# Causal attention on one core: projections, values and output projections as pairs of 64-column tiles

**Trace summary.** How to read it: one execution, slowest core, us unless ns; L and a number is a source line. 1 busy time by engine, 2 the same in 40 slices (tenths; PEclk the granted TensorE clock), 3 DMA queues, 4 the chain that set the end, 5 groups by cost and what they waited for, 6 DMA issues and landing times.

```text
span 1679.0 us, 29147 instructions
## 1 busy us (share of the span) xinstructions
PE 1655.4 (99%) x9922; PEld 1044.8 (62%) x9922; DVE 1327.1 (79%) x2761; ACT 1002.7 (60%) x2013; POOL 887.6 (53%) x685
## 2 busy tenths in 40 slices
PE   9999999999999999999999999998999999999998
PEld 6566656655665566556655665664666767666767
DVE  5477777777777777777777777775999999999997
ACT  3256666656666566656656665664676566666662
POOL 2133333334333334333334333333899999999995
PEclk9999999999999999999999999999999999999999
DMA  8000000000000000000000000010000000000000
GB/s 179 26 1 1 1 1 2 1 1 1 1 1 1 1 1 1 1 1 1 1 1 1 1 2 1 1 26 1 1 1 7 7 1 7 1 7 7 1 7 13
DMA packets 30036, 13.55 MB, mean 8 GB/s; under 512 B 17066, under 2 KB 29380, under 8 KB 29892
## 3 DMA queue, kind: packets, MB, share of 16 engines
q1 hardware_dynamic: 29892, 11.70, 3.1%
HBM read 9.60 MB, written 2.10 MB: 7 GB/s over the span
## 4 chain that ended last, share of the span: by engine, by line
PE 91%; DVE 6%; issue 1%; ACT 1%; SPq 0%; DMA 0%; POOL 0%; DVEq 0%; ACTq 0%
PE pair L928 16%; PE flip L945 16%; PE accum L966 11%; PE pair L2653 8%; PE misc L893 7%; PE misc L1012 4%; PE flip L2678 4%; PE flip L2666 4%; PE misc L906 3%; PE flip L2718 3%; PE accum L990 3%; PE pair L856 2%; PE accum L2678 2%; PE accum L2666 2%; PE accum L994 2%
## 5 line engine op out<-in xcount | busy, mean ns | idle before, releaser
L381 POOL TENSOR_SCALAR probs<-probs,recip 128x256 f32<-128x256 f32 (+5 forms) x448 | 332.6, 757 | 698.4 <-DVE recip L614 698.4
L455 ACT ACTIVATE probs<-pair,neg_max 128x768 f32<-128x768 f32 (+5 forms) x448 | 332.3, 750 | 210.1 <-DVE neg_max L596 210.1
L596 DVE TENSOR_REDUCE neg_max<-pair 128x1 f32<-128x768 f32 (+7 forms) x512 | 372.7, 754 | 32.2 <-PE pair L928 9.7
L945 PEld LDWEIGHTS flip<-ident,probs 128*128 128x128 f32 x2048 | 228.2, 141 | 143.4 <-issue 68.9
L928 PE MATMUL pair<-qk_sb 64*128 64x512 f32 (+3 forms) x1536 | 292.4, 505 | 5.1 <-ACT probs_last L455 3.5
L945 PE MATMUL flip<-ident,probs 128*128 128x128 f32 x2048 | 280.3, 277 | 1.8 <-ACT slots L417 1.8
L417 ACT ACTIVATE slots<-flip 128x512 f32<-128x512 f32 x320 | 183.8, 595 | 161.4 <-PE flip L945 161.4
L587 DVE TENSOR_TENSOR pair<-pair,mask 128x128 f32<-128x128 f32 x512 | 137.0, 292 | 80.0 <-PE pair L928 80.0
L966 PE MATMUL accum<-slots,v_sb 128*64 128x512 f32 (+3 forms) x1024 | 194.3, 521 | 3.5 <-ACT slots L417 3.5
L1502 POOL TENSOR_TENSOR prod<-xnT,qs 128x1024 f32<-128x1024 f32 (+3 forms) x32 | 180.2, 5637 | 6.8 <-DVE xnT L2195 4.8
L2653 PE MATMUL pair<-slow_sb,h_T 128*128 128x512 f32 x384 | 181.8, 598 | 0.0
(11 more groups left out here) (216 smaller groups left out, 2571.7 us busy)
## 6 DMA issues: line engine op xcount, KB each, us to landing
out<-x SPq DMA_DIRECT2D x8, 256.0 KB, 2.3
x<-in_L_attn_x SPq DMA_DIRECT2D x3, 512.0 KB, 5.7
slow_sb<-in_L_attn_w_slow SPq DMA_DIRECT2D x3, 512.0 KB, 8.3
w_qk<-in_L_attn_qkv_w SPq DMA_DIRECT2D x2, 512.0 KB, 7.2
xn<-in_L_ffn_W SPq DMA_DIRECT2D x1, 1024.0 KB
x<-in_L_attn_x SPq DMA_DIRECT2D x2, 256.0 KB, 3.2
w_v<-in_L_attn_qkv_w SPq DMA_DIRECT2D x1, 512.0 KB, 7.5
bv_bc<-in_L_attn_qkv_b SPq DMA_DIRECT2D x1, 512.0 KB, 7.5
```

Of the source, the lines that this page charges most:

```text
L381: pool.tensor_scalar(part, part, recip[:, u % 2, row, h:h + 1], 0.0, ALU.mult, ALU.add).then_inc(scaled, 1)
L455: act.activation(dst, pair[h][:, lo:hi], ACT.Exp, bias=neg_max[:, u % 2, row, h:h + 1], accum_out=row_sum[:, u % 2, row, h:h + 1]).then_in ...
L596: dve.tensor_reduce(out=neg_max[:, u % 2, row, h:h + 1], in_=pair[h][:, lo:hi], axis=AX.X, op=ALU.max, negate=True).then_inc(max_ready, 1)
L945: last = pe.transpose(flips[bank][:, P * k:P * (k + 1)], src[:, P * k:P * (k + 1)], ident[:])
```

**Old kernel.**

| | before |
|---|---|
| median of 3 runs | 1680.71 us (1679.3 to 1680.73) |
| profiled execution: time / span | 1680.76 us / 1679.0 us |
| TensorE matmul busy | 1655.4 us (99%), 9922 instructions |
| TensorE weight load busy | 1044.8 us (62%), 9922 instructions |
| VectorE busy | 1327.1 us (79%) |
| ScalarE busy | 1002.7 us (60%) |
| share of TensorE in the chain that ended last | 91% |
| granted TensorE clock (mean) | 0.998 |

**Computes.**

```python
xn = layernorm(x)
qkv = einsum('bse,ehd->bshd', xn, qkv_w) + qkv_b
q, k, v = split(qkv, 3, axis=-1)
logits = einsum('bqhd,bkhd->bhqk', q, k) / sqrt(64)
logits = where(tril, logits, large_negative)
probs = softmax(logits)
attn = einsum('bhqk,bkhd->bqhd', probs, v)
x = x + einsum('bqhd,hde->bqe', attn, out_w) + out_b + ffn(xn)
# then a second layer: fast-weight attention, and a mixture of experts
```

**Patch.** Each product of `project`, `project_values` and `join` is written as two products of 64 columns of the weights each, which write partitions 0 to 63 and 64 to 127 of `misc`. Order, waits and semaphores stay.

```diff
+HALVES = slice(0, 64), slice(64, 128)
 ...
-                pe.matmul(misc[:], lhsT=w_qk[:, c, P * n:P * (n + 1)], rhs=xnT[:, u // PAIRS, 512 * half:512 * (half + 1)],
-                          start=True, stop=True).then_inc(misc_made, 1)
+                for part in HALVES:
+                    last = pe.matmul(misc[part, :], lhsT=w_qk[:, c, P * n + part.start:P * n + part.stop],
+                                     rhs=xnT[:, u // PAIRS, 512 * half:512 * (half + 1)], start=True, stop=True)
+                last.then_inc(misc_made, 1)
 ...
                 for r in range(2):
-                    last = pe.matmul(misc[:, 256 * r:256 * (r + 1)], lhsT=xnT[:, b, P * (2 * c + r):P * (2 * c + r + 1)],
-                                     rhs=w_v[:, P * n:P * (n + 2)], start=True, stop=True)
+                    at = P * (2 * c + r)
+                    for part in HALVES:
+                        last = pe.matmul(misc[part, 256 * r:256 * (r + 1)], lhsT=xnT[:, b, at + part.start:at + part.stop],
+                                         rhs=w_v[:, P * n:P * (n + 2)], start=True, stop=True)
                 last.then_inc(misc_made, 1)
 ...
                 for r in range(GB):
                     at = P * ROW_ORDER[g].index(r)
-                    last = pe.matmul(misc[:, P * r:P * (r + 1)], lhsT=att_T[:, g, at:at + P], rhs=outw_sb[:, u % PAIRS, :],
-                                     start=True, stop=True)
+                    for part in HALVES:
+                        last = pe.matmul(misc[part, P * r:P * (r + 1)], lhsT=att_T[:, g, at + part.start:at + part.stop],
+                                         rhs=outw_sb[:, u % PAIRS, :], start=True, stop=True)
                 last.then_inc(misc_made, 1)
```

**Predicted.** TensorE was taken to bound the kernel; per unit 1.25 + 0.20 - 0.10 - 0.20 = 1.15 us, over 32 units about 35 us of loss, gave 1715 us, range 1690 to 1745 us.

**After the run.** New time over old: 1.0225, so slower.

The change makes the kernel slower: 1718.05 us (1715.55 to 1718.89, 4 runs) against 1680.01 us (1679.25 to 1680.73, 4 runs); the ratio is 1.0225, 95% interval 1.0211 to 1.0239, 38.0 us by the medians.

The account below looks back on a forecast made before the run.

Parts of the forecast that it names:

- TensorE bounds, and what is added reaches the end: Whole kernel: TensorE is busy 99% of the span, with 91% of the chain of waits; added work reaches the end nearly in full.
- Two halves stream side by side, so the products cost the same: Changed products: a pair of 64-column tiles streams at about the pace of one full product, 1.87 us for two pairs.
- Leaving a group of pairs for transposes costs 0.15 us: Five groups per unit between transposes: each pays 0.15 us at its exit, with the entry 1.25 us in all.
- Entering from transposes costs some 0.10 us: Transposes ahead of pairs: entry costs about 0.10 us, probably less than the 0.20 us from a full projection.
- Two groups ahead of scores pay the entry alone: Two groups per unit ahead of scores: entry only, 0.20 us in all, as they changed shape behind them already.
- The projection ahead of the weighing pays 0.10 us at its entry and saves 0.20 us: Projection before the products with the values: pays 0.10 us earlier, saves the 0.20 us entry into the weighing.
- Narrower weight loads win 0.1 us in each output projection: Two output projections per unit: narrower weight loads may win some 0.1 us each, 0.20 us in the sum.

**Why the prediction was right.**

The forecast of 1715 us met 1718.05 us (its own sum, 32 x 1.15 us, is 36.8 us and not the 35 us that it rounded to), and its mechanism is the main cause of the measured outcome: TensorE was full, and the change made it pass more often between the full 128 x 128 array and 64-column tiles, which costs it about 1.2 us in each of the 32 units, 38.0 us in all. Point by point:

- *TensorE bounds, and what is added reaches the end.* Right: TensorE's busy time rose by 38.9 us and the span by 36.6 us; no other engine's busy time moved by more than 4 us.
- *Two halves stream side by side, so the products cost the same.* Right: projections, values and output projections are busy for 277.5 us after, 274.2 us before, with twice the instructions. With the second half of every pair left out the kernel still took 1715.8 us.
- *Leaving a group of pairs for transposes costs 0.15 us.* Right for the group's own row: a projection between transposes went from 0.86 to 1.01 us. The four transposes behind it, ahead of scores, also rose, from 0.53 to 0.58 us, which the forecast did not have.
- *Entering from transposes costs some 0.10 us.* Near: eight transposes ahead of pairs rose from 0.93 and 0.94 us to 1.02 us, so 0.08 to 0.09 us. It is no fixed price: with pairs in three of the eight groups alone, eight transposes that follow a whole group and precede pairs took 0.97 us, 0.03 us more than before. This miss and the transposes' 0.05 us of the step before offset each other, which is luck: the parts of a unit that hold the changed groups and their transposes grew by 1.22 us, forecast 1.15 us.
- *Two groups ahead of scores pay the entry alone.* For the values this step missed in size: the first half of the values with its transposes grew by 0.15 us, not 0.10 us. Leaving pairs of columns for the scores' pairs of rows is a passing too, dearer by 0.06 us than from the full array (1.02 against 0.96 us).
- *The projection ahead of the weighing pays 0.10 us at its entry and saves 0.20 us.* Right: its transposes rose from 0.94 to 1.02 us, the projection fell from 1.06 to 0.91 us, and the products with the values behind it from 1.35 to 1.30 us, so the 0.20 us are there in full. With pairs only there and in the two groups ahead of scores the kernel took 1678.8 us (ratio 0.9991, interval 0.9982 to 1.0000): pairs where the neighbour behind has another shape anyway cost nothing in sum, as the saving at the weighing pays for the values.
- *Narrower weight loads win 0.1 us in each output projection.* Near in size for one: the output projection ahead of transposes went from 1.00 to 1.03 us although it now pays 0.15 us for leaving, which leaves 0.12 us, and its weight loads spread over 0.85 us, before over 0.97 us. That the loads' width is the reason was argued only. Leaving out half of those loads changed nothing more (1.02 us). The one ahead of scores went from 1.09 to 1.02 us, but left whole, with pairs in the five groups between transposes, it took 1.02 us too; so the gain there can't be put down to narrower loads.

The price belongs to the place and not to the pairs. With the first half of the values moved directly behind the products with the values, which have the same shape, the kernel with the change fell from 1718.1 to 1712.7 us, and the same move with whole products gained nothing (1681.9 us, against 1679.1 us for the kernel before beside it). With pairs only in the five groups between transposes it took 1711.3 us, 30.5 us of loss. That and the 2.0 us by which the kernel with pairs in the three other groups came out lower don't add up to 38.0 us: some 9.5 us belong to neighbours of both kinds. The rows place about 8 us of them. Left whole among pairs, the projection ahead of the weighing and the output projection ahead of scores each took 0.07 us less than before, and their weights began to load just as much ahead of the first matmul. And two groups of eight transposes that precede pairs take 0.05 us less (0.97 against 1.02 us) where they follow a whole group than where they follow a passing. That is 32 x (2 x 0.07 + 2 x 0.05) us. What lets the load start earlier in the one place is open.

What TensorE loses at a passing is seen in its weight loads. Between groups of one shape the next weights can load early, 0.43 us ahead of the first transpose behind a projection; between shapes the load begins with the first matmul, on both sides of the group: behind transposes, for 0.17 us before it no weights load. The Trainium skill, TensorEngine Tiling (Array Packing), section Key Properties, says that changing the tiling mode drains the engine, and that different tiles can work in parallel; the trace agrees with both (the late loads, and 1.01 us for a projection with one half or with both). How the 0.15 us divide between the drain and the late load, these runs don't tell.

**What to carry to other kernels.**

Cutting a product that already fills the array into halves gains no streaming time; it only changes the tile shape, and a full TensorE pays for each change of shape on both sides of a group, here 0.03 to 0.09 us to enter from transposes and 0.15 us to leave for them. So look at a group's neighbours in program order: give it the shape that they have, or put groups of one shape next to each other, and read the price from start to start in the timeline, because it is booked to the groups beside it. Before moving a group to save a passing, see which bank or buffer its place gave time to empty: moving a projection behind the products with the values turned a saving into a wait of 0.44 us in every unit, and the kernel took 1723.0 us.

**What the runs showed of the hardware that was not expected.**

- A group of half products takes as long with one half as with both (projection 1.01 us each, output projection 1.02 against 1.03 us): half of the array's columns idle saves nothing, and using them costs nothing.
- Between passings, a group takes the same time as one product of 512 columns, two of 256 or four of 128 (1.01 to 1.03 us each): passing is paid once per group, not once per product.
- Passing from pairs of columns to pairs of rows is not free either (1.02 us for values ahead of scores, 0.96 us from the full array).
- A whole group's time depends on more than its direct neighbours: the second output projection, whole in both cases, took 1.09 us among whole groups and 1.02 us where the group before the transposes was pairs. Its first weight load began with its first matmul in the one and 0.07 us ahead of it in the other; why was not explained.
